# Network of a two-stream GNN kernel: a step's last quarter behind the next step's first product, and two second-layer products ahead of fourth-layer transposes

## The chip, the cores and the metric

One core of a Trainium2 chip. The metric is the device time of one launch in microseconds; lower is better.

## What is computed

A graph network over 100000 nodes of 64 features and 25000 edges, in float32. The first half gathers and sums weighted messages per node and sends each node's row (192 inputs) through a network of four layers; the second half is two edge convolutions with a batch norm each. The change touches the four-layer network alone:

```python
h = jnp.concatenate([mi, mo, x], axis=1)
for W, b, g, be in ((W1, b1, g1, be1), (W2, b2, g2, be2), (W3, b3, g3, be3), (W4, b4, g4, be4)):
    h = jnp.tanh(_layer_norm(h @ W + b, g, be))
return h          # x1 = x + h
```

## The kernel before, in words

Five engines run programs of their own and meet at semaphores. The kernel goes through its stages one after the other: a pass that stores h @ W1 for all nodes, the message sums that are scattered into that table, **the network** (this case), then the two convolutions and the output.

In the network the 100000 nodes are 25 blocks of 128 partitions x 32 nodes x 64 features. Block 2j + u belongs to stream u (0 or 1) of turn j; there are 14 turns, of which 0 to 11 have a block in both streams, turn 12 one in stream 0 alone, and turn 13 only finishes. A block is worked in four quarters q = 0 to 3, each one PSUM bank of 512 columns: bank 4u + q belongs to quarter q of stream u for the whole network, whatever it holds. For layer l (0 to 3; the product of layer 0 was already made) a quarter goes through these operations; the short names are used in all that follows:

- P(u,l)[q], TensorE, `products` (lines 1393 and 1395): one bias matmul and four pairs of matmuls of the quarter by the layer's weights, into the bank. There is none for l = 0.
- sq(u,l)[q], ScalarE, `squares` (line 1237): squares of the bank, for the variance. For l = 0 it is `first_squares`, fsq (line 1246), from the loaded block.
- rs(u,l)[q], VectorE, `row_sums` (line 870): sums of the squares. For l = 0 it is `first_sums`, fsum (line 879).
- root(u,l), GpSimd, `layer_root`/`first_root` (lines 600 to 608): one over the standard deviation, once for all four quarters, so it waits for rs[3]. It is eleven small operations that wait for each other (one more for l = 0).
- sc(u,l)[q], VectorE, `scale` (line 892): the bank times the root, into SBUF. At l = 0 both inputs are in SBUF.
- T(u,l)[q], TensorE, `transposes` (line 1387): four transposes of the scaled quarter, back into the bank.
- th(u,l)[q], ScalarE, `tanhs` (line 1253): tanh of the bank into SBUF, which P(u,l+1)[q] reads.
- After layer 3: back(u)[q], TensorE, `transposes_back` (line 1387 too), and add(u)[q], VectorE, `add_input` (line 902), which adds x; the block is stored by a DMA of the SP queue, which then also loads the stream's next block.

The layers of one stream are filled in between with those of the other. Every engine works in the fixed order that its `m_turn` writes out; nothing is planned at run time. VectorE's and GpSimd's orders are not touched by the change. VectorE's in a turn j: for each q sc(0,0)[q] and add(0)[q] of the turn before; sc(1,3) of the turn before; for each q rs(0,1)[q], sc(1,0)[q]; add(1) of the turn before; for each q rs(1,1)[q], sc(0,1)[q]; rs(0,2), sc(1,1); rs(1,2), sc(0,2); fsum(0) of the next turn; rs(0,3), sc(1,2); fsum(1) of the next turn; rs(1,3), sc(0,3).

What each instruction waits for stays the same as well: P(u,l)[q] waits for th(u,l-1)[q], T(u,l)[q] for sc(u,l)[q] (at l = 0 also for add(u)[q] of the turn before, which frees the bank), th(u,l)[q] for T(u,l)[q], sq(u,l)[q] for P(u,l)[q]. The turns are run by `by_pairs`, two to an iteration of a hardware loop.

Of the kernel before, what the change touches and what calls it, by code (L numbers as in the profile page):

```python
# [41 lines left out]
Q = 4  # L42
# [24 lines left out]
def wait(eng, sem, value):  # L67

    if isinstance(value, int) and value <= 0:
        return  # L70
    eng.wait_ge(sem, value)


def past(n, k):

    return not isinstance(n, int) or n >= k


def exists(j, u):

    return not isinstance(j, int) or 0 <= j < STREAM[u]
# [7 lines left out]
def final(j, u):  # L89

    return 32 if isinstance(j, int) and 2 * j + u == NB - 1 else 16


def nth(l, j, q):

    return Q * LAYERS * j + Q * l + q + 1


def inner(l, j, q):

    return Q * (LAYERS - 1) * j + Q * (l - 1) + q + 1
# [57 lines left out]
def gnn_kernel(nc, x, src, dst, attr, ew, mlp, conv, out, y_tab, x1_tab, agg_tab):  # L159
    ctx = ExitStack()  # L160
    with ctx:
# [174 lines left out]
        def cols(ap):  # L336
            return ap.rearrange("p (c d) -> p c d", d=D)
# [808 lines left out]
        def _(act):  # L1146
# [82 lines left out]
            act.wait_ge(S["loads_g"], 16 * 4 * LAYERS)  # L1229
            act.wait_ge(S["gain_ready"], 1)  # L1230

            def squares(u, l, j):
                if exists(j, u):
                    for q in range(Q):
                        act.wait_ge(S[f"m_z{u}"], inner(l, j, q))
                        wait(act, S[f"m_zss{u}"], inner(l, j, q) - Q)
                        a.activation(z_sq[u][:, q * SQ:(q + 1) * SQ].rearrange("p (c d) -> p c d", d=D + 1)[:, :, 0:D],  # L1237
                                     cols(psum[4 * u + q][:, :]), ACT.Square)\
                            .then_inc(S[f"m_zsq{u}"], 1)

            def first_squares(u, j):
                if exists(j, u):
                    act.wait_ge(S[f"m_y{u}"], 16 * j + final(j, u))
                    for q in range(Q):
                        wait(act, S[f"m_fss{u}"], Q * (j - 1) + q + 1)
                        a.activation(blk[u][:, q * W:(q + 1) * W], y_in[u][:, q * W:(q + 1) * W], ACT.Square)\
                            .then_inc(S[f"m_fsq{u}"], 1)

            def tanhs(u, l, j):
                if exists(j, u):  # L1250
                    for q in range(Q):
                        act.wait_ge(S[f"m_zt{u}"], nth(l, j, q))
                        a.activation(h_t[u][:, q * W:(q + 1) * W], psum[4 * u + q][:, :], ACT.Tanh,  # L1253
                                     bias=shift[:, l:l + 1], scale=gain_r[:, l:l + 1]).then_inc(S[f"m_h{u}"], 1)

            def m_turn(j, jp):
                tanhs(0, 0, j)
                tanhs(1, 3, j - 1)
                squares(0, 1, j)
                tanhs(1, 0, j)  # L1260
                for l in (1, 2):
                    squares(1, l, j)
                    tanhs(0, l, j)
                    if l == 2:
                        first_squares(0, j + 1)
                    squares(0, l + 1, j)
                    tanhs(1, l, j)
                first_squares(1, j + 1)
                squares(1, 3, j)
                tanhs(0, 3, j)  # L1270

            for u in range(2):
                first_squares(u, 0)
            by_pairs(act, TURNS, m_turn, ahead=3)


# [90 lines left out]
        def _(pe):  # L1367
# [16 lines left out]
            def four(bank, source, q):  # L1384

                for a in range(Q):
                    last = t_.transpose(bank[:, a * 128:(a + 1) * 128],  # L1387
                                        source[:, q * W + a * 128:q * W + (a + 1) * 128], ident[:, :])
                return last

            def layer(bank, source, l, q):

                t_.matmul(bank[:, :], ones3[:, :], b_row[:, l].rearrange("p c d -> p (c d)"), start=True, stop=False)
                for a in range(Q):
                    last = t_.matmul(bank[:, a * 128:(a + 1) * 128],  # L1395
                                     source[:, q * W + a * 128:q * W + (a + 1) * 128], w_blk[:, l, :],
                                     start=False, stop=(a == Q - 1))
                return last
# [49 lines left out]

            pe.wait_ge(S["a_scattered"], 32 * ECOL)

            def products(u, l, j):
                if exists(j, u):
                    for q in range(Q):
                        pe.wait_ge(S[f"m_h{u}"], nth(l - 1, j, q))
                        layer(psum[4 * u + q], h_t[u], l, q).then_inc(S[f"m_z{u}"], 1)

            def transposes(u, l, j):
                if exists(j, u):
                    for q in range(Q):
                        pe.wait_ge(S[f"m_zn{u}"], nth(l, j, q))  # L1460
                        if l == 0 and past(j, 1):
                            pe.wait_ge(S[f"m_out{u}"], Q * (j - 1) + q + 1)
                        four(psum[4 * u + q], z_nrm[u], q).then_inc(S[f"m_zt{u}"], 1)

            def transposes_back(u, j):
                if exists(j, u):
                    for q in range(Q):
                        pe.wait_ge(S[f"m_h{u}"], nth(LAYERS - 1, j, q))
                        four(psum[4 * u + q], h_t[u], q).then_inc(S[f"m_back{u}"], 1)

            def m_turn(j, jp):
                transposes_back(0, j - 1)
                transposes(0, 0, j)
                transposes(1, 3, j - 1)
                products(0, 1, j)
                transposes_back(1, j - 1)
                transposes(1, 0, j)
                for l in (1, 2):
                    products(1, l, j)
                    transposes(0, l, j)  # L1480
                    products(0, l + 1, j)
                    transposes(1, l, j)
                products(1, 3, j)
                transposes(0, 3, j)

            by_pairs(pe, TURNS, m_turn, ahead=3)

            for i in range(2):
# [137 lines left out]
```

## Time and profile before

| | us |
|---|---|
| median of 3 runs | 4327.65 (4327.43 to 4334.49) |
| time of the profiled execution | 4325.27 |
| its span | 4323.5 |
| network within it, first to last transpose | 1382.7 to 2178.5 |
| a full turn of the network | 62.22 |

Over the whole span TensorE is busy for 68%, VectorE for 67%, GpSimd for 64% and ScalarE for 35%; these are averages over stages of quite different limits. In the slices of the network TensorE shows eight tenths and more and a granted clock of nine tenths and more. The profile names an instruction by its line, so P is L1393 and L1395, T and back are both L1387. The timeline view merges an engine's neighbours of one line into a row; "x12" on L1387 is three quarters of four transposes.

### The profile page before, as it was taken

What the parts mean: (1) busy time and instruction counts of PE and PEld (TensorE: products, weight loads), DVE (VectorE), ACT (ScalarE), POOL (GpSimd) and SP (SyncE); (2) the same over time, 40 slices, a digit from 0 to 9 for tenths busy, and PEclk for the clock granted to TensorE, in tenths of its full rate; (3) what the DMA queues carried; (4) which work ended last, traced back from release to release, by engine and by line L of the source; (5) the groups of instructions that cost most, each with busy time, mean ns of one, the idle gap of its engine ahead of it and who ended that gap; (6) DMA issues with size and microseconds to landing.
All of it is one profiled execution on the core that took longest, in us unless ns stands there. A gap on an engine that the chain in (4) does not pass through costs nothing. (4 is left out here: it accounts for less than half of the span.)

```text
span 4323.5 us, 51256 instructions
## 1 busy us (share of the span) xinstructions
PE 2935.7 (68%) x14356; PEld 1948.6 (45%) x14356; DVE 2900.9 (67%) x5869; ACT 1514.5 (35%) x2740; POOL 2747.1 (64%) x3105
## 2 busy tenths in 40 slices
PE   5776544444443888888855665555578878877878
PEld 4554322222222666666644444444544444444612
DVE  8887867767763777776655554444267777777477
ACT  3442111111112666666533333333234444444200
POOL 7775878878875333343367777777677777776000
PEclk8777776776766999999965555555777777777877
DMA  4552222222224345334312222222645555565699
GB/s 155 180 178 55 18 18 18 19 18 18 18 18 97 145 172 192 146 152 183 123 36 39 37 37 37 37 37 37 234 128 125 124 136 126 131 168 151 256 418 387
DMA packets 237999, 497.65 MB, mean 115 GB/s; under 512 B 146097, under 2 KB 146609, under 8 KB 204849
## 3 DMA queue, kind: packets, MB, share of 16 engines
q1 hardware_dynamic: 86536, 431.71, 26.3%
q0 software_dynamic: 150528, 64.35, 15.6%
q8 instruction: 48, 0.79, 0.1%
q14 instruction: 79, 0.64, 0.0%
q10 hardware_dynamic: 808, 0.17, 0.0%
HBM read 302.23 MB, written 193.83 MB: 115 GB/s over the span
## 5 line engine op out<-in xcount | busy, mean ns | idle before, releaser
L661 POOL DMA_INDIRECT agg_tab<-v_buf,to_i x392 | 632.2, 1613 | 186.1 <-issue 127.1
L565 POOL DMA_INDIRECT y_tab<-v_buf,to_i x392 | 625.2, 1595 | 196.5 <-issue 136.4
L1425 PE MATMUL bank<-blk,e_buf 128*64 128x512 f32 x784 | 286.8, 897 | 488.0 <-DVE e_buf L851 488.0
L559 POOL DMA_INDIRECT area<-in_x,end_i x392 | 418.0, 1066 | 124.4 <-issue 120.1
L654 POOL DMA_INDIRECT area<-agg_tab,end_i x392 | 388.1, 990 | 121.5 <-issue 114.2
L654 POOL DMA_INDIRECT area<-x_tab,end_i x392 | 380.8, 971 | 129.4 <-issue 115.2
L1387 PE MATMUL bank<-ident,area 128*128 128x128 f32 x2000 | 283.7, 283 | 159.2 <-DVE area L892 131.5
L1425 PEld LDWEIGHTS bank<-blk,e_buf 128*64 128x64 f32 x784 | 86.3, 202 | 654.0 <-issue 596.9
L1528 PE MATMUL bank<-ident,e_buf 128*128 128x128 f32 x392 | 101.9, 410 | 395.8 <-DVE e_buf L1020 272.4
L1395 PE MATMUL bank<-w_blk,area 128*128 128x128 f32 x2400 | 349.1, 289 | 0.0
L1253 ACT ACTIVATE area<-bank,shift,gain_r 128x512 f32<-128x512 f32 x400 | 293.7, 778 | 104.9 <-PE bank L1387 100.0
L870 DVE TENSOR_REDUCE m_stat<-area 128x8 f32<-128x520 f32 x300 | 207.4, 691 | 174.1 <-ACT area L1237 158.1
L1395 PEld LDWEIGHTS bank<-w_blk,area 128*128 128x128 f32 x2400 | 291.9, 192 | 68.6 <-issue 68.6
L1387 PEld LDWEIGHTS bank<-ident,area 128*128 128x128 f32 x2000 | 222.4, 143 | 210.3 <-DVE area L892 125.6
L1165 ACT ACTIVATE v_buf<-bank 128x256 f32<-128x256 f32 (+1 forms) x296 | 134.1, 453 | 386.4 <-DMA y_tab<-v_buf,to_i 303.6
L828 DVE TENSOR_TENSOR blk<-bank,e_key 128x2048 f32<-128x2048 f32 x98 | 224.1, 2287 | 64.2 <-PE bank L1375 64.2
L1375 PE MATMUL bank<-ident,e_key 128*128 128x128 f32 x1568 | 253.4, 314 | 8.8 <-issue 7.9
L1375 PEld LDWEIGHTS bank<-ident,e_key 128*128 128x128 f32 x1568 | 238.8, 228 | 39.7 <-issue 38.7
L608 POOL TENSOR_SCALAR m_stat<-m_stat 128x32 int32<-128x32 int32 x75 | 19.4, 259 | 371.0 <-DVE m_stat L870 371.0
L1528 PEld LDWEIGHTS bank<-ident,e_buf 128*128 128x128 f32 x392 | 65.0, 203 | 420.2 <-DVE e_buf L1020 286.5
L1165 ACT ACTIVATE col_sums<-bank 128x1 f32 (+1 forms) x98 | 16.8, 171 | 664.3 <-PE bank L1559 398.4
L1237 ACT ACTIVATE area<-bank 128x512 f32<-128x512 f32 x300 | 176.4, 596 | 182.3 <-PE bank L1395 145.0
(224 smaller groups left out, 6816.1 us busy)
## 6 DMA issues: line engine op xcount, KB each, us to landing
agg_tab<-wide SPq DMA_DIRECT2D x52, 992.0 KB, 11.5
area<-y_tab SPq DMA_DIRECT2D x48, 1024.0 KB, 8.1
y_tab<-wide SPq DMA_DIRECT2D x24, 1024.0 KB
area<-in_x SPq DMA_DIRECT2D x24, 1024.0 KB, 6.2
x_tab<-area SPq DMA_DIRECT2D x24, 1024.0 KB, 4.8
blk<-x_tab SPq DMA_DIRECT2D x48, 512.0 KB, 3.7
blk<-agg_tab SPq DMA_DIRECT2D x48, 512.0 KB
y_tab<-wide SPq DMA_DIRECT2D x48, 512.0 KB, 2.7
```

The lines of the kernel that those rows point to most:

```text
L559: g.indirect_dma_start(out=area[0:P, (2 * t + e) * D:(2 * t + e + 1) * D], out_offset=None, in_=x[0:N, :], in_offset=bass.IndirectOffsetOn ...
L565: g.indirect_dma_start(out=y_tab[:, :], out_offset=bass.IndirectOffsetOnAxis(ap=to_i[:, e, t:t + 1], axis=0), in_=vals[:, t // GT % 2, t % ...
L654: g.indirect_dma_start(out=area[0:P, (2 * t + e) * D:(2 * t + e + 1) * D], out_offset=None, in_=(x1_tab if i == 0 else agg_tab[0])[0:N, :] ...
L661: g.indirect_dma_start(out=agg_tab[i][:, :], out_offset=bass.IndirectOffsetOnAxis(ap=to_i[:, 0, t:t + 1], axis=0), in_=vals[:, (i * EG + t ...
L828: v.tensor_tensor(out=a_same[h].rearrange("p (e k) i -> p e k i", e=2), in0=psum[h][0:P, 0:4 * P].unsqueeze(1).unsqueeze(1).to_broadcast([ ...
L870: v.tensor_reduce(out=m_stat[:, u, 0, q * GC:(q + 1) * GC], in_=z_sq[u][:, q * SQ:(q + 1) * SQ].rearrange("p (c d) -> p c d", d=D + 1), ax ...
L1237: a.activation(z_sq[u][:, q * SQ:(q + 1) * SQ].rearrange("p (c d) -> p c d", d=D + 1)[:, :, 0:D], cols(psum[4 * u + q][:, :]), ACT.Square)\
L1253: a.activation(h_t[u][:, q * W:(q + 1) * W], psum[4 * u + q][:, :], ACT.Tanh, bias=shift[:, l:l + 1], scale=gain_r[:, l:l + 1]).then_inc(S ...
L1375: return t_.matmul(bank[0:P, at_c:at_c + P], e_key[:, b, e, k:k + 1].to_broadcast([P, P]), idp, start=True, stop=True)
L1387: last = t_.transpose(bank[:, a * 128:(a + 1) * 128], source[:, q * W + a * 128:q * W + (a + 1) * 128], ident[:, :])
L1395: last = t_.matmul(bank[:, a * 128:(a + 1) * 128], source[:, q * W + a * 128:q * W + (a + 1) * 128], w_blk[:, l, :], start=False, stop=(a ...
L1425: last = t_.matmul(psum[2 + h][e * D:(e + 1) * D, 0:4 * P], hw[:, b, 2 * h + k, 1 - e, :], a_same[h][:, 2 * e + k, :], start=k == 0, stop= ...
```

## The change

ScalarE's and TensorE's `m_turn` are rewritten; `squares`, `tanhs`, `products` and `transposes` get a range of quarters. Nothing is computed differently and no instruction is added or taken away.

```diff
             def m_turn(j, jp):
                 tanhs(0, 0, j)
+                squares(0, 1, j, 0, 2)
                 tanhs(1, 3, j - 1)
-                squares(0, 1, j)
-                tanhs(1, 0, j)
-                for l in (1, 2):
-                    squares(1, l, j)
-                    tanhs(0, l, j)
-                    if l == 2:
-                        first_squares(0, j + 1)
-                    squares(0, l + 1, j)
-                    tanhs(1, l, j)
-                first_squares(1, j + 1)
-                squares(1, 3, j)
-                tanhs(0, 3, j)
+                squares(0, 1, j, 2, Q)
+                tanhs(1, 0, j, 0, Q - 1)
+                for u, l in ((1, 1), (0, 2), (1, 2), (0, 3), (1, 3)):
+                    if l == 3:
+                        first_squares(u, j + 1)
+                    squares(u, l, j, 0, 1)
+                    tanhs(u, l - 1, j, Q - 1, Q)
+                    squares(u, l, j, 1, Q)
+                    tanhs(1 - u, l - 1 + u, j, 0, Q if l - 1 + u == 3 else Q - 1)
...
             def m_turn(j, jp):
                 transposes_back(0, j - 1)
                 transposes(0, 0, j)
+                products(0, 1, j, 0, 2)
                 transposes(1, 3, j - 1)
-                products(0, 1, j)
+                products(0, 1, j, 2, Q)
                 transposes_back(1, j - 1)
-                transposes(1, 0, j)
-                for l in (1, 2):
-                    products(1, l, j)
-                    transposes(0, l, j)
-                    products(0, l + 1, j)
-                    transposes(1, l, j)
-                products(1, 3, j)
-                transposes(0, 3, j)
+                transposes(1, 0, j, 0, Q - 1)
+                for u, l in ((1, 1), (0, 2), (1, 2), (0, 3), (1, 3)):
+                    products(u, l, j, 0, 1)
+                    transposes(u, l - 1, j, Q - 1, Q)
+                    products(u, l, j, 1, Q)
+                    transposes(1 - u, l - 1 + u, j, 0, Q if l - 1 + u == 3 else Q - 1)
```

So on both engines two things move. (a) In each of the five steps (1,1), (0,2), (1,2), (0,3), (1,3) the last quarter T(u,l-1)[3] is no longer the end of the transposes before, but comes behind P(u,l)[0]; on ScalarE th(u,l-1)[3] comes behind sq(u,l)[0], and at l = 3 also behind the four first squares of the next turn, which used to come after it. Only T(0,3) keeps its four quarters together. (b) At the head of the turn P(0,1)[0] and P(0,1)[1] come ahead of T(1,3) of the turn before, where all of P(0,1) came behind it; on ScalarE sq(0,1)[0] and [1] come ahead of th(1,3).

## Rows read from the trace of the kernel before

**Rows 1.** Busy time of each engine in one full turn (columns: PE, PEld, DVE, ACT, POOL)

```profile
1654.22:1716.44 62.22, 55.14 (x377) 42.23 (x376) 44.92 (x72) 40.98 (x65) 24.13 (x91) 1.00 0.44 167
```

**Rows 2.** Who waited for whom within the network, 1380 to 2180 us

```profile
PE bank L1387 <- DVE area L892: 131.5, 111, 59.0
PE bank L1387 <- DVE area L902: 27.6, 47, 1.0
```

**Rows 3.** Timeline of TensorE over one turn: start, length, line, tiles, count, idle before

```profile
1641.96 2.42 PE L1387 MATMUL bank<-ident,area 128*128 128x128 f32 x16 [0.96 <-DVE area L902]
...
1660.90 0.38 PE L1393 MATMUL bank<-b_row,ones 3*128 3x512 bf16 x1
...
1665.11 0.38 PE L1393 MATMUL bank<-b_row,ones 3*128 3x512 bf16 x1
...
1666.42 1.47 PE L1387 MATMUL bank<-ident,area 128*128 128x128 f32 x12
1668.60 0.66 PE L1387 MATMUL bank<-ident,area 128*128 128x128 f32 x4 [0.71 <-DVE area L892]
1669.19 0.38 PE L1393 MATMUL bank<-b_row,ones 3*128 3x512 bf16 x1
...
1677.94 0.66 PE L1387 MATMUL bank<-ident,area 128*128 128x128 f32 x4 [0.54 <-DVE area L892]
1678.53 0.38 PE L1393 MATMUL bank<-b_row,ones 3*128 3x512 bf16 x1
...
1687.27 2.84 PE L1387 MATMUL bank<-ident,area 128*128 128x128 f32 x24 [0.54 <-DVE area L892]
...
1692.81 3.05 PE L1387 MATMUL bank<-ident,area 128*128 128x128 f32 x20 [0.54 <-DVE area L902]
1695.79 0.38 PE L1393 MATMUL bank<-b_row,ones 3*128 3x512 bf16 x1
...
1706.53 0.38 PE L1393 MATMUL bank<-b_row,ones 3*128 3x512 bf16 x1
...
1714.83 0.38 PE L1393 MATMUL bank<-b_row,ones 3*128 3x512 bf16 x1
```

**Rows 4.** Timeline of ScalarE from sq(1,2)[3] to th(1,2)[3] of the same turn

```profile
1666.62 0.60 ACT L1237 ACTIVATE area<-bank 128x512 f32<-128x512 f32 x1 [0.81 <-PE bank L1395]
1667.12 2.96 ACT L1253 ACTIVATE area<-bank,shift,gain_r 128x512 f32<-128x512 f32 x4
1669.97 2.18 ACT L1246 ACTIVATE blk<-area 128x512 f32<-128x512 f32 x4
1672.05 1.07 ACT L1237 ACTIVATE area<-bank 128x512 f32<-128x512 f32 x2
...
1678.63 0.78 ACT L1253 ACTIVATE area<-bank,shift,gain_r 128x512 f32<-128x512 f32 x1 [0.42 <-PE bank L1387]
```

**Rows 5.** Timeline of VectorE: add(1), rs(1,2)[3], sc(0,2)[3], fsum(0), and a lone stream

```profile
1641.13 2.48 DVE L902 TENSOR_TENSOR area<-bank,area 128x512 f32<-128x512 f32 x4
...
1667.25 0.69 DVE L870 TENSOR_REDUCE m_stat<-area 128x8 f32<-128x520 f32 x1
1667.87 0.68 DVE L892 TENSOR_TENSOR area<-bank,m_stat 128x512 f32<-128x512 f32 x1
1670.62 2.46 DVE L879 TENSOR_REDUCE m_first<-blk 128x8 f32<-128x512 f32 x4 [2.08 <-ACT blk L1246]
...
2151.80 0.69 DVE L870 TENSOR_REDUCE m_stat<-area 128x8 f32<-128x520 f32 x1 [0.71 <-ACT area L1237]
2156.17 2.48 DVE L892 TENSOR_TENSOR area<-bank,m_stat 128x512 f32<-128x512 f32 x4 [3.68 <-POOL m_stat L603]
```

**Rows 6.** Timeline of GpSimd: first and last operation of root(1,3)

```profile
1686.82 0.22 POOL L608 TENSOR_SCALAR m_stat<-m_stat 128x32 int32<-128x32 int32 x1 [0.33 <-DVE m_stat L870]
...
1691.46 0.80 POOL L603 TENSOR_TENSOR m_stat<-m_stat 128x32 f32<-128x32 f32 x1
```

**Rows 7.** The SP queue: issue of the next block of stream 0

```profile
1693.14 0.43 SPq L326 DMA_DIRECT2D area<-y_tab  x1
```

More of the change, by code:

```diff
@@ L1230, in _, with squares @@
             act.wait_ge(S["gain_ready"], 1)
-            def squares(u, l, j):
+            def squares(u, l, j, first=0, end=Q):
                 if exists(j, u):
-                    for q in range(Q):
+                    for q in range(first, end):
                         act.wait_ge(S[f"m_z{u}"], inner(l, j, q))
@@ L1247, in first_squares, with tanhs @@
                             .then_inc(S[f"m_fsq{u}"], 1)
-            def tanhs(u, l, j):
+            def tanhs(u, l, j, first=0, end=Q):
                 if exists(j, u):
-                    for q in range(Q):
+                    for q in range(first, end):
                         act.wait_ge(S[f"m_zt{u}"], nth(l, j, q))
@@ L1449, in _, with products, transposes @@
             pe.wait_ge(S["a_scattered"], 32 * ECOL)
-            def products(u, l, j):
+            def products(u, l, j, first=0, end=Q):
                 if exists(j, u):
-                    for q in range(Q):
+                    for q in range(first, end):
                         pe.wait_ge(S[f"m_h{u}"], nth(l - 1, j, q))
                         layer(psum[4 * u + q], h_t[u], l, q).then_inc(S[f"m_z{u}"], 1)
-            def transposes(u, l, j):
+            def transposes(u, l, j, first=0, end=Q):
                 if exists(j, u):
-                    for q in range(Q):
+                    for q in range(first, end):
                         pe.wait_ge(S[f"m_zn{u}"], nth(l, j, q))
```

## The prediction

> **What bounds the kernel now.** I read the busy time by windows first, to find the stage of the change: it is the network alone, 795 us of the span. There a full turn lasts 62.22 us, in which TensorE is busy for 55.1, VectorE for 44.9, ScalarE for 41.0 and GpSimd for 24.1, at a granted clock of 1.00, that is 2.4 GHz [rows 1]. So TensorE sets the pace, and its 7 us of gaps per turn are what an order can give back. The list of waits says what ends them: sc (L892) and add (L902), both VectorE [rows 2]; of the 131.5 us one entry of 59.0 is the wait for the network's first data, which leaves 72.5 + 27.6 = 100 us of gaps. The timeline gives their place, and each turn looks like the last (the marks of two turns lie 62.22 apart). A turn falls into these pieces, from P(u,l)[0] to the next step's P[0] [rows 3]:
> - (0,2), (1,2): 8.29 each (1660.90 to 1669.19). Here T(0,2)[0] to [2] run in a block and [3] waits 0.71 us for sc(0,2)[3].
> - (0,3): 9.34 (1669.19 to 1678.53). Every T(1,2) waits for VectorE, which had to do the four fsum first.
> - (1,3): 8.74 to T(0,3)[3] at 1687.27, paced in the same way.
> - head: 27.56, from T(0,3)[3] at 1687.27 to P(0,2)[0] at 1714.83. P(0,1)[0] starts at 1695.79, P(1,1)[0] at 1706.53.
>
> **Durations.** P to P is 1.40 (1660.90 to 1665.11 is three), P to T 1.31 (1665.11 to 1666.42), T to T in a block 0.44 (x12 take 1.47, x24 take 2.84), T to P 0.59 (1668.60 to 1669.19) [rows 3]. After a start of P, its sq starts 1.51 later (1665.11 to 1666.62); ScalarE goes from a sq to a th in 0.50, from th to th in 0.67 (my reading of a row of four; the x4 row also holds a wait), over four fsq in 2.08, and th starts 0.69 after its T (1677.94 to 1678.63) [rows 3, 4]. rs starts 0.63 after its sq, sc 0.61 after that, T at the earliest 0.73 after its sc [rows 3 to 5]. From rs[3] to the first sc of that root it is 4.37 where nothing else is in the way (2151.80 to 2156.17) [rows 5].
>
> **(a) The last quarter behind a product.** TensorE from P(u,l)[0] = 0: T[3] 1.31, P[1] 1.90, P[2] 3.30, P[3] 4.71, the other stream's T[0] 6.02, [1] 6.46, [2] 6.90, next P[0] 7.49. The work is the same, the 0.7 us wait is covered by P[0]: sc[3] starts at 4.71 + 1.51 + 0.63 + 0.61 = 7.46, its T may start at 8.19, and now it is due only at 7.5 + 1.31 = 8.8. Three loops must each fit. *Next P[0] needs th[0] of that stream*: sq[3] at 4.71 + 1.51 = 6.22, th[0] 6.72, its end 0.78 later, and a hand-off. No row shows a P that was held by a th for longer than an ordinary gap; sq to rs takes 0.03 beyond the squares' length and sc to T 0.05, so I take 0.06, and bound it by 0 and 0.2. This gives **7.56**, with 7.49 and 7.70 as ends. *The root*: before, sc[3] was done at 6.97 + 0.68 and the next rs[0] had to wait until 8.29 + 1.51 + 0.63, 2.8 us, and the root ran under that. Now rs(u,l)[0] comes early, and what is late next is the root: rs[3] to sc[0] 4.37, then sc, rs, sc, rs, sc, rs to the next rs[3], 5 x 0.61 = 3.0, so 7.4. It fits with 0.1 to spare, and VectorE waits a microsecond in front of sc[0] at no cost, since T[0] comes only at 6.0. *TensorE itself*: 7.49. So each plain step gives 8.29 - 7.56 = 0.73.
>
> At (0,3) th(0,2)[3] now stands behind four fsq and sq(0,3)[0]. From P(0,3)[0] = 0: th[0] starts at -0.84, th[2] at 0.50, fsq at 1.17, sq[0] 3.25, th[3] 3.75, ends 4.53 and is handed on at 4.6. P(0,3)[3], which waits for it, is due at 4.71: covered, with a tenth to spare; if it came late, P[3] and all behind it would move by as much. fsum starts 0.65 after fsq, at 1.82, four of them at 0.60, then rs, sc in turns at 0.60: sc(1,2)[0] at 4.8, [2] 7.2, [3] 8.4. T(1,2)[2] can start at 7.94, P(1,3)[0] 0.59 later: **8.53** for 9.34, a gain of 0.81. Step (1,3): th(1,2)[2] starts at 0.11, fsq at 0.78, as far behind P[0] as 1669.97 is behind 1669.19 [rows 3, 4], so VectorE's chain of fsum, rs and sc is what it was: T(0,3)[3] at 8.75, gain 0.
>
> **(b) Two products ahead of T(1,3).** In the marks of rows 3, T(0,0)[3] starts at 1692.81, held by add(0), and nothing before it moves. P(0,1)[0] can start at 1693.40 and not at 1695.79: it fills the time in which T(1,3) waited for sc(1,3) (x20 of T take 2.98 to the next P where five blocks of 0.44 and one 0.15 do). P[1] 1694.81, T(1,3) 1696.12 to 1697.44, P[2] 1698.03, P[3] 1699.44, against 1700.00 before. Its sq 1700.95, rs 1701.58, sc(1,0)[3] 1702.19, add(1)[0] 1702.79. T(1,0)[0] starts 0.83 after that (1641.13 to 1641.96 in the turn before [rows 3, 5]): 1703.62, then at 0.60 each behind add: [2] 1704.82. P(1,1)[0] 1705.41, and one step of 7.57 on P(0,2)[0]: 1712.98 against 1714.83. back(1) now comes later than before relative to P(0,1), and costs nothing: VectorE is at add(1) only at 1702.79, back(1)[0] runs at 1700.75. The head gives **1.85**, of which (b) is near 0.6 and the rest (a).
>
> **Queues moved past.** No DMA moves within SP's order; the loads follow add and T(0,0). The next block of stream 0 is asked for at 1693.14 [rows 7] and its fsq comes some 39 us later; 4 us less of that costs nothing. The stores and the clearing of later tables ride in the same queue, the turn's DMA share is 0.44 [rows 1].
>
> **Sum.** Per turn 0.73 + 0.73 + 0.81 + 0 + 1.85 = 4.12, so 58.1 for 62.2. Turns 0 to 11 have both streams; turn 0 has no head with a turn before but gains the same wait at each of its steps, so I count 12 x 4.12 = 49.4. Turn 12 has one stream; TensorE's work there hangs together behind each root, and I give it 0. 4325.27 - 49.4 = 4275.9 in the profiled execution's own time, 0.05% under the median of the runs, by which it would be 2.4 more. I say 4276. What lies behind the network starts when the last store has landed, so it moves as a whole.
>
> **Rivals.** *(1) Half the gain.* A hand-off or a boundary T-P costs 0.3 to 0.4 more where it was never the limit, and steps come out near 7.9: 0.39 for each of three, 0.5 at (0,3), 0.6 + 0.2 in the head, 2.5 a turn: 4295. For it: three loops lie within 0.15 of each other, so small errors all count one way. Against: each term was read at the same neighbours. *(2) The root is drawn out: slower.* root(1,3) takes from 1686.82 to 1692.26, 5.44 us, while VectorE runs sc(0,0) beside it, which reads both its inputs from SBUF [rows 6]; a plain root takes about 3.5 of the 4.37 from rs[3] to sc[0] [rows 5]. If the roots of plain steps, which now set when sc starts, were as long as root(1,3), the root's loop would be 7.4 + 1.9 = 9.3, over 8.29. The two plain steps and the one in the head would lose 1.0 each where the other pieces keep 1.4: 1.6 a turn more, 4344. It decides from a plain root of 4.4 us on. Against it: from layer 1 on sc reads a bank and not two tiles of data, and rs reads one tile. The Trainium skill has a rule for the long one (SBUF — State Buffer, SBUF: two separate sides): a VectorE operation with two SBUF inputs takes the port pair that it shares with GpSimd's reads for its whole length, and the other one stands still. root(1,3) agrees with it by its 5.44. By the rule this rival would need the root itself, the SBUF half of sc's inputs beside a bank, to count as such an input. *(3) The first squares hold P[3].* If fsq ran at its full length 0.62 and not 0.52, th(0,2)[3] would be 0.4 late, P(0,3)[3] 0.3, and half a microsecond a turn is lost: 4282, inside the forecast's range. *(4) It does nothing*: gaps covered by P[0] come back at the next wait of VectorE's, as at (1,3), everywhere: 4326. Against it, VectorE is idle 17 us a turn and waited for sq, that is for TensorE.
>
> **How the numbers follow.** About 0.2% is what a measurement of this kernel can tell from no change. Forecast, with (3): 0.65. (1): 0.22, faster too. (2): 0.06, slower. (4): 0.05. Some 0.02 for what I do not see. Lower end: every plain step at 7.49 and a little more at (0,3), 0.5 a turn more: 4270, and 5 for the runs' own spread, 4265. Upper end: rival (1) with the spread, 4298. Faster 0.89, same 0.05, slower 0.06.
>
> **What would show it.** In the profile after: marks of two turns 58.1 apart; steps (0,2) and (1,2) of 7.56, (0,3) of 8.5, (1,3) still 8.75 to T(0,3)[3]; no TensorE wait of 0.70 for L892; VectorE waiting for GpSimd (L603) about 1 us at each plain step; TensorE busy above 94% of a turn. Wrong, if steps are above 8, if GpSimd's operations of the plain steps come out at double length, or if P(0,3)[3] waits for L1253.

## The result, and the profile after

The changed kernel takes 4272.25 us (median of 4 runs, 4265.19 to 4279.01), the kernel before 4327.54 (4 runs); the ratio is 0.9871, 95% interval 0.9854 to 0.9889. The forecast was 4276. The profiled execution took 4272.89 us, its span is 4271.1. In the changed kernel TensorE's lines are two lower: P is L1391 and L1393, T and back are L1385.

Busy time of each engine in one full turn of the changed kernel, from P(1,2)[0] to the same mark one turn later (columns as in [rows 1]):

```profile
1641.52:1699.28 57.76, 53.56 (x378) 42.07 (x377) 44.68 (x74) 40.22 (x65) 23.93 (x90) 1.00 0.47 179
```

A turn takes 57.76 us for 62.22 at the same clock of 1.00, with the same instructions (a count that differs by one or two is the window's edge or a missing record). Its list of waits, within 1380 to 2130 us, has these entries of VectorE and TensorE:

```profile
PE bank L1385 <- DVE area L892: 95.4, 51, 58.5
DVE area L892 <- POOL m_stat L603: 31.7, 29, 3.7
PE bank L1385 <- DVE area L902: 27.6, 47, 1.0
PEld bank L1391 <- ACT area L1253: 8.6, 37, 0.3
```

Without the first wait of the stage the L892 entry is 36.9 us where it was 72.5 [rows 2]; the 27.6 for L902, the pacing of T(0,0) and T(1,0) by add, has not moved. What has grown is VectorE's wait for GpSimd, 31.7 us in 29 waits for 8.6 in 3, and the wait of a product's first weight load (PEld) for a tanh, 8.6 us in 37 waits for 1.9 in 11.

The timeline of TensorE in the changed kernel, first from P(1,2)[0] on, then the head of the next turn:

```profile
1641.52 0.39 PE L1391 MATMUL bank<-b_row,ones 3*128 3x512 bf16 x1
...
1642.83 0.60 PE L1385 MATMUL bank<-ident,area 128*128 128x128 f32 x4
1643.36 0.38 PE L1391 MATMUL bank<-b_row,ones 3*128 3x512 bf16 x1
...
1646.17 0.39 PE L1391 MATMUL bank<-b_row,ones 3*128 3x512 bf16 x1
...
1647.48 1.60 PE L1385 MATMUL bank<-ident,area 128*128 128x128 f32 x12
1649.02 0.38 PE L1391 MATMUL bank<-b_row,ones 3*128 3x512 bf16 x1
...
1650.33 0.60 PE L1385 MATMUL bank<-ident,area 128*128 128x128 f32 x4
...
1653.67 0.39 PE L1391 MATMUL bank<-b_row,ones 3*128 3x512 bf16 x1
...
1656.96 0.66 PE L1385 MATMUL bank<-ident,area 128*128 128x128 f32 x4 [0.54 <-DVE area L892]
1657.55 0.38 PE L1391 MATMUL bank<-b_row,ones 3*128 3x512 bf16 x1
...
1666.30 2.84 PE L1385 MATMUL bank<-ident,area 128*128 128x128 f32 x24 [0.54 <-DVE area L892]
...
1671.82 0.66 PE L1385 MATMUL bank<-ident,area 128*128 128x128 f32 x4 [0.54 <-DVE area L902]
1672.41 0.39 PE L1391 MATMUL bank<-b_row,ones 3*128 3x512 bf16 x1
...
1682.55 1.82 PE L1385 MATMUL bank<-ident,area 128*128 128x128 f32 x12 [0.96 <-DVE area L902]
1684.31 0.38 PE L1391 MATMUL bank<-b_row,ones 3*128 3x512 bf16 x1
...
1691.79 0.39 PE L1391 MATMUL bank<-b_row,ones 3*128 3x512 bf16 x1
```

The pieces of the turn are read off the marks, against those of [rows 3]:

| piece | before | forecast | after |
|---|---|---|---|
| (0,2), (1,2), each | 8.29 | 7.56 | 7.49 and 7.50 |
| (0,3), to P(1,3)[0] | 9.34 | 8.53 | 8.53 |
| (1,3), to T(0,3)[3] | 8.74 | 8.75 | 8.75 |
| head, to P(0,2)[0] | 27.56 | 25.71 | 25.49 |
| turn | 62.22 | 58.11 | 57.76 |

T(0,2)[3] at 1650.33 follows P(0,3)[0] with no wait, where it waited 0.71. VectorE and GpSimd in the changed kernel, around the step (1,2) from 1641.52, are these, rs(0,2)[3] with sc(1,1)[3] and its root first:

```profile
1640.83 0.69 DVE L870 TENSOR_REDUCE m_stat<-area 128x8 f32<-128x520 f32 x1
1641.44 0.68 DVE L892 TENSOR_TENSOR area<-bank,m_stat 128x512 f32<-128x512 f32 x1
1643.66 0.69 DVE L870 TENSOR_REDUCE m_stat<-area 128x8 f32<-128x520 f32 x1 [1.54 <-ACT area L1237]
1645.29 0.69 DVE L892 TENSOR_TENSOR area<-bank,m_stat 128x512 f32<-128x512 f32 x1 [0.93 <-POOL m_stat L603]
```

```profile
1641.72 0.22 POOL L608 TENSOR_SCALAR m_stat<-m_stat 128x32 int32<-128x32 int32 x1 [3.97 <-DVE m_stat L870]
1642.02 0.57 POOL L603 TENSOR_TENSOR m_stat<-m_stat 128x32 f32<-128x32 f32 x2
...
1644.91 0.25 POOL L603 TENSOR_TENSOR m_stat<-m_stat 128x32 f32<-128x32 f32 x1
```

The root runs from 1641.72 to 1645.16, 3.44 us and not the 5.44 of [rows 6]. From rs(0,2)[3] to sc(0,2)[0] it is 4.46 here, and from rs(1,1)[3] to sc(1,1)[0] in the next turn 4.36, for the 4.37 of the lone stream [rows 5]. VectorE's wait in front of rs[0] has become 1.54, and 0.93 stand in front of sc[0]. In the kernel before it waited 2.78 in front of rs(1,2)[0]:

```profile
1663.04 0.70 DVE L870 TENSOR_REDUCE m_stat<-area 128x8 f32<-128x520 f32 x1 [2.78 <-ACT area L1237]
```

ScalarE in the changed kernel, th(0,2)[0] to [2] at the end of the step (1,2), and th(0,2)[3] behind the first squares in the step (0,3):

```profile
1648.18 2.11 ACT L1253 ACTIVATE area<-bank,shift,gain_r 128x512 f32<-128x512 f32 x3
...
1652.72 0.80 ACT L1253 ACTIVATE area<-bank,shift,gain_r 128x512 f32<-128x512 f32 x1
```

### The profile page after: what moved, and what is told of

It reads as the page before. It is cut to its first block and busy times, and to the rows that moved or that the text cites. A ratio compares the mean times of both kernels' runs of the same rounds, so it can differ in the third digit from the quotient of the medians.

```text
span 4271.1 us, 51256 instructions
## 1 busy us (share of the span) xinstructions
PE 2917.9 (68%) x14356; PEld 1944.9 (46%) x14356; DVE 2899.3 (68%) x5869; ACT 1505.3 (35%) x2740; POOL 2748.5 (64%) x3105
## 5 line engine op out<-in xcount | busy, mean ns | idle before, releaser
L1385 PE MATMUL bank<-ident,area 128*128 128x128 f32 x2000 | 275.1, 280 | 123.1 <-DVE area L892 95.4
L1393 PE MATMUL bank<-w_blk,area 128*128 128x128 f32 x2400 | 349.3, 289 | 0.0
L1393 PEld LDWEIGHTS bank<-w_blk,area 128*128 128x128 f32 x2400 | 292.0, 192 | 68.5 <-issue 68.5
L1385 PEld LDWEIGHTS bank<-ident,area 128*128 128x128 f32 x2000 | 226.1, 144 | 152.5 <-DVE area L892 68.3
L1556 PE MATMUL bank<-msg,same 128*128 128x64 f32 x1568 | 236.0, 314 | 0.0
```

Of the source, the lines that this page charges most:

```text
L1385: last = t_.transpose(bank[:, a * 128:(a + 1) * 128], source[:, q * W + a * 128:q * W + (a + 1) * 128], ident[:, :])
L1393: last = t_.matmul(bank[:, a * 128:(a + 1) * 128], source[:, q * W + a * 128:q * W + (a + 1) * 128], w_blk[:, l, :], start=False, stop=(a ...
L1556: last = t_.matmul(psum[6][0:P, k * D:(k + 1) * D], same[:, b, k // 2 * 2 + j, k % 2 * P:(k % 2 + 1) * P], msg[:, b, k // 2 * 2 + j, :], s ...
```

## The experiments

The time of the whole kernel moves from run to run by more than some of these effects, so each run is read by the network in its profile, from the start of the first T row (the x16 row with a wait near 58 us) to that of the x32 row, which begins with T(0,3) of turn 12, and by the length of a turn between two x24 rows, which begin with T(0,3)[3]. The network is 790.40 us before (1382.72 to 2173.12) and 736.80 after (1383.47 to 2120.27): 53.6 less. The ratios of the head, the steps, the last tanh and the spread sums are against 19 further runs of the kernel before, with a median of 4324.09 us.

**The head alone.** The kernel before with part (b), on both engines:

```diff
                 transposes(0, 0, j)
+                products(0, 1, j, 0, 2)
                 transposes(1, 3, j - 1)
-                products(0, 1, j)
+                products(0, 1, j, 2, Q)
...
                 tanhs(0, 0, j)
+                squares(0, 1, j, 0, 2)
                 tanhs(1, 3, j - 1)
-                squares(0, 1, j)
+                squares(0, 1, j, 2, Q)
```

> The kernel before with part (b) alone: P(0,1)[0] and [1] ahead of T(1,3), sq(0,1)[0] and [1] ahead of th(1,3). My theory: P(0,1)[3] ends 0.62 us earlier, and what hangs on it (rs(0,1)[3], sc(1,0)[3], add(1), T(1,0)) by as much; the steps stay at 8.29, 9.34 and 8.74. A turn of 61.6, about 7 us in all: 4320. Rival A, the parts only work together (the head's gain is caught by the next step's wait): a turn of 62.2, 4327. Rival B, most of the gain is in the head, where TensorE no longer waits for four scales of T(1,3): a turn below 60.5, under 4307.

Measured: 4320.75 us, ratio 0.9989 (0.9980 to 0.9999); network 782.40, a turn of 61.59 between these rows:

```profile
1625.87 2.90 PE L1388 MATMUL bank<-ident,area 128*128 128x128 f32 x24 [0.55 <-DVE area L892]
...
1687.46 2.84 PE L1388 MATMUL bank<-ident,area 128*128 128x128 f32 x24 [0.54 <-DVE area L892]
```

So (b) gives 0.63 a turn and 8.0 us in the network, and it gives it alone. Both rivals fall.

**The steps alone.** The changed kernel with the head in the old order:

```diff
                 transposes(0, 0, j)
-                products(0, 1, j, 0, 2)
                 transposes(1, 3, j - 1)
-                products(0, 1, j, 2, Q)
+                products(0, 1, j)
...
                 tanhs(0, 0, j)
-                squares(0, 1, j, 0, 2)
                 tanhs(1, 3, j - 1)
-                squares(0, 1, j, 2, Q)
+                squares(0, 1, j)
```

> The changed kernel without part (b): the head of the turn in the old order, the last quarter of each step behind a product. My theory: steps of 7.50, 7.50, 8.53 and 8.75 as in the changed kernel, head 0.62 longer, a turn of 58.4, 4280. Rival A: also 4280 or a little above. Rival B: a turn near 60 and 4300.

Measured: 4280.29 us, ratio 0.9893 (0.9877 to 0.9910); network 744.84.

```profile
1610.07 2.91 PE L1384 MATMUL bank<-ident,area 128*128 128x128 f32 x24 [0.54 <-DVE area L892]
...
1668.48 2.84 PE L1384 MATMUL bank<-ident,area 128*128 128x128 f32 x24 [0.54 <-DVE area L892]
```

A turn of 58.41. The steps give 45.6 us (790.4 - 744.8), the head 8.0, together the 53.6 that the whole change gives. The parts add up. So they do without the turns at the ends, over the ten turns 1 to 10: 38.2 and 6.3 us for 44.4.

**The last tanh ahead of the first squares.** At l = 3 ScalarE keeps the old order of th(u,2)[3] and fsq:

```diff
                     if l == 3:
+                        tanhs(u, l - 1, j, Q - 1, Q)
                         first_squares(u, j + 1)
                     squares(u, l, j, 0, 1)
-                    tanhs(u, l - 1, j, Q - 1, Q)
+                    if l < 3:
+                        tanhs(u, l - 1, j, Q - 1, Q)
```

> The changed kernel, but at the steps (0,3) and (1,3) ScalarE does th(u,2)[3] ahead of the four first squares, as the kernel before did, and not behind them. My theory: those steps are paced by a chain of fsq, fsum, rs and sc that starts at the first fsq. th[3] must wait for its T at 1.31 + 0.69 = 2.0 us into the step, so the first fsq starts at 2.67 and not at 1.17 and 0.78: 1.5 us more at (0,3), 1.9 at (1,3). A turn of 61.2, 4313. Rival: ScalarE is busy for two thirds only, and an order on it costs nothing, or the early th[3] even helps P[3]: 4272 or below.

Measured: 4319.03 us, ratio 0.9987 (0.9977 to 0.9997); network 776.52, 39.7 more than in the changed kernel. ScalarE and then TensorE at the step (0,3), which starts with P(0,3)[0] at 1662.62:

```profile
1664.57 0.78 ACT L1253 ACTIVATE area<-bank,shift,gain_r 128x512 f32<-128x512 f32 x1 [0.68 <-PE bank L1387]
1665.25 2.18 ACT L1246 ACTIVATE blk<-area 128x512 f32<-128x512 f32 x4
```

```profile
1662.62 0.39 PE L1393 MATMUL bank<-b_row,ones 3*128 3x512 bf16 x1
...
1672.60 0.38 PE L1393 MATMUL bank<-b_row,ones 3*128 3x512 bf16 x1
...
1683.20 0.98 PE L1387 MATMUL bank<-ident,area 128*128 128x128 f32 x7 [0.54 <-DVE area L892]
```

The first fsq stands 2.63 us into the step, the step is 9.98 and (1,3) 10.60, where 10.0 and 10.6 were expected. A turn takes 61.05 for 57.76: 3.3 of the 4.46 us that the change gives a turn, three quarters, hang on this one place, which looks like a detail of it: fsq must not stand behind a tanh that waits for a transpose. ScalarE is idle for a third of the turn all the while.

Four of the turns take 61.9 and not 61.05, some 3.4 of the 39.7 us, and there the granted clock is lower. In the one from 1744.24 on it has a mean of 0.77 from 1743 to 1750, that is partly 1.2 GHz, after TensorE was busy for 2.09 of the 4.00 us from 1739 to 1743; over the changed kernel's full turns it is 1.00. Why it falls in this run was not tried.

**A longer root, before and after.** In both kernels the root of layers 1 and 2 repeats one product three times more:

```diff
-                step(times(z, y, t))
+                for _ in range(4 if long else 1):
+                    step(times(z, y, t))
...
-                    inv_std(m_stat[:, u, :, :], S[f"m_rstd{u}"], False)
+                    inv_std(m_stat[:, u, :, :], S[f"m_rstd{u}"], False, l < 3)
```

> The kernel before, with three more operations that repeat a product (same result) in the root of layers 1 and 2, about 0.32 us each, 0.95 together. My theory: before the change the root had cover. From rs(1,1)[3] to sc(1,1)[0] there are 4.69 us in a plain step where 4.37 are needed, and what sc[0] is late by fades, as VectorE then waits 0.2 less in front of each rs. A turn of 62.3 for 62.22, and some 2 us in the lone turn 12: network 793 for 790. Rival: the root was near the limit before as well, and 0.6 us of it show at each of two steps a turn: 63.4, network 806.

> The same three operations in the changed kernel. My theory: here the root's loop, 4.37 + 3.0, is as long as the step of 7.5 but for a tenth, so 0.95 more makes it 8.35, and the two plain steps (0,2) and (1,2) take about 0.87 more each; the other pieces of the turn have cover for it. A turn of 59.5 for 57.76, network 760 for 737. Rival: VectorE's wait of 0.9 us in front of sc[0] is spare, TensorE alone sets the step, and the turn stays at 57.8.

Measured, one run each, beside runs of the kernel before of 4316.45 (median of 7): 4318.42 in the kernel before, network 794.85; 4284.36 in the changed one, network 759.25. The longer root takes 4.43 us for 3.44, so 0.99 were added and not 0.95. Over the turns 1 to 10 this makes a turn of 62.43 for 62.22 in the kernel before, and 59.46 for 57.79 in the changed one. So the same 0.99 us cost 0.21 a turn before the change and 1.67 after it, and 4.5 against 22.5 us in the network. The waits of L892 for the root show it, the first row of the long root before, the second after:

```profile
1647.38 0.69 DVE L893 TENSOR_TENSOR area<-bank,m_stat 128x512 f32<-128x512 f32 x1 [0.59 <-POOL m_stat L603]
```

```profile
1644.79 0.69 DVE L893 TENSOR_TENSOR area<-bank,m_stat 128x512 f32<-128x512 f32 x1 [1.87 <-POOL m_stat L603]
```

Before, the cover was nearly enough; the fading was over-rated by some 0.1 a step. After, the two plain steps take 8.40 and 8.44 (from P(0,2)[0] at 1631.69 on), 0.91 and 0.94 more, while (0,3) gets 0.19 shorter, 8.34. The root's loop sets the step as soon as it is longer than 7.5, and it had 0.05 to 0.08 us of slack. The wait of 0.93 in front of sc[0] is no slack.

**The first squares and sums spread.** What keeps (0,3) and (1,3) long is the four fsum in front of them, and VectorE has 1.54 and 0.93 us idle in every plain step. So two fsum of the next turn go into each of the four last steps, and the fsq one step earlier, between sq[1], sq[2] and sq[3]. VectorE's new loop, without the loops that it takes the place of and without ScalarE's part:

```diff
...
+                for u, l, uf, at in ((0, 2, 0, 0), (1, 2, 0, 2), (0, 3, 1, 0), (1, 3, 1, 2)):
+                    for q in range(Q):
+                        if q == 0:
+                            first_sums(uf, j + 1, at, at + 1)
+                        row_sums(u, l, j, q)
+                        if q == 0:
+                            first_sums(uf, j + 1, at + 1, at + 2)
+                        scale(1 - u, l - 1 + u, j, q)
...
```

> The changed kernel with the first squares and sums of the next turn spread, two quarters to a step: fsum in VectorE's waits of the steps (0,2) to (1,3), one ahead of rs[0] (1.5 us idle there) and one between rs[0] and sc[0] (0.9 us idle), fsq one step earlier in ScalarE's gaps. My theory: the steps (0,3) and (1,3) are long only because four fsum stand in front of them; spread, (0,3) takes 7.5 as the plain ones, and T(0,3)[3] comes 8.2 into (1,3), when sc(0,3)[3] is done. A turn of 56.2, 19 us less than the changed kernel: 4253. Rival: the two fsum delay rs[0] and sc[0] and with them the root, whose loop has a tenth to spare, so each plain step grows by some 0.3 and the gain is halved or gone: 4262 to 4275.

Measured: 4250.44 us, ratio to the kernel before 0.9822 (0.9806 to 0.9839); network 721.38, a turn of 56.13 (1599.26 to 1655.39). VectorE in the step (0,3), from fsum(1)[0] to sc(1,2)[0]:

```profile
1640.27 0.68 DVE L880 TENSOR_REDUCE m_first<-blk 128x8 f32<-128x512 f32 x1
1641.90 0.69 DVE L871 TENSOR_REDUCE m_stat<-area 128x8 f32<-128x520 f32 x1 [0.95 <-ACT area L1236]
1642.51 0.68 DVE L880 TENSOR_REDUCE m_first<-blk 128x8 f32<-128x512 f32 x1
1643.43 0.69 DVE L893 TENSOR_TENSOR area<-bank,m_stat 128x512 f32<-128x512 f32 x1 [0.24 <-POOL m_stat L604]
```

The step (0,3) takes 7.49 for 8.53 and (1,3) 8.14 for 8.75, and the plain steps stay at 7.49. Both fsum run in what was idle. One stands in the wait for rs[0], the other under the root, and sc[0] still waits 0.24 us: the rival, a delayed root, falls. The network is 15.4 us shorter than in the changed kernel, where 19 were expected. The turns give their part, 1.65 each, but turn 1 took 59.31 us at a granted clock of 0.94 and the next one 56.11 at 1.00: TensorE, busy for 5.34 of the 6 us from 1424 to 1430, was granted 0.82 in the 6 us after that and 0.53 in the next 5.

**A scale ahead in the head.** On top of that, VectorE does sc(0,0)[q + 1] ahead of add(0)[q]:

```diff
-                for q in range(Q):
-                    scale(0, 0, j, q)
+                scale(0, 0, j, 0)
+                for q in range(Q):
+                    if q + 1 < Q:
+                        scale(0, 0, j, q + 1)
                     add_input(0, j - 1, 1 - jp, q)
```

> The changed kernel as it is, once more beside the kernel before and the next one, since the runs of both kernels spread by more than the effects that are told apart here. Network 736.8, turn 57.76 again, ratio to before near 0.988; the spread of the total comes from outside the network.

> The kernel with the first squares and sums spread, and in the head VectorE does sc(0,0)[q + 1] ahead of add(0)[q], so that its wait of 0.66 us for back(0)[0] is filled. My theory: the head's chain is back(0)[0], then eight operations of VectorE at 0.60 and T(1,3) behind them; it ends 0.6 us earlier, a turn of 55.5 for 56.1, network 714 for 721, 7 us less than the spread version. Rival: P(0,1)[0] and [1] already cover the wait for T(1,3), so only P(0,1)[0] moves, by the last add, and TensorE catches up at T(1,0), which waits for add(1): 56.1.

Measured side by side: the changed kernel 4259.52 us, ratio 0.9868 (0.9851 to 0.9884), network 736.30, a turn of 57.76 or 57.77; the new one 4236.00 us, ratio 0.9810 (0.9793 to 0.9826), network 710.07, a turn of 55.52:

```profile
1644.99 2.84 PE L1392 MATMUL bank<-ident,area 128*128 128x128 f32 x24 [0.58 <-DVE area L893]
...
1650.52 0.38 PE L1398 MATMUL bank<-b_row,ones 3*128 3x512 bf16 x1
```

P(0,1)[0] now comes 5.53 us after T(0,3)[3], for 6.11 in the changed kernel, and the 0.6 reaches the end of the turn. The network is 11.3 us shorter than in the spread version, where 7 were expected: the turns explain 7.3 (12 x 0.61). Most of the rest lies in two turns of the spread version's run that had a lower granted clock: its turn 1 was 3.1 us longer than a gain of 0.61 explains, at 0.94 for 1.00, and its turn 12 2.2 longer, at 0.83 for 0.85, while turn 0 was 0.6 shorter. What the full turns show of this order is the 7.3. This version beats both kernels, by 23.5 us the changed one (4259.52 - 4236.00).

## Why the prediction was right, point by point

**The bound.** TensorE's gaps were what the order gave back. No work changed, and what the change gave, 53.6 us in the network, is 52.4 in the span of the profiled executions; the network began 0.75 us later and what lies behind it took 0.45 more.

**(a).** P[0] covers the wait for sc[3], and the three loops meet at 7.4 to 7.5, where 7.4 to 7.56 had been worked out. The term that was mis-sized is T to P, 0.59 by the row 1668.60 to 1669.19 of [rows 3]: that T had just waited. In a block, or alone between two P, it is 0.53 (1642.83 to 1643.36). TensorE's own sum is then 7.37, and P[3] starts at 4.65 and not 4.71. What sets the step is the hand-off, as forecast, at 7.50: P[3] at 4.65, sq 1.51 later, th(0,2)[0] 0.50 later at 1648.18, its length 0.77, and 0.07 to P(0,3)[0] at 1649.02. The 0.07 is the term that no row had shown and that was taken as 0.06. The root's loop ends at the same place in this step, by sc(0,2)[2] at 1647.70, 0.73 to its T and 0.59 to P(0,3)[0]; in the step (0,2) of the next turn it leaves 0.09, and the step is 7.49 all the same. So each of the two plain steps is 0.06 shorter than forecast, and the head 0.22: T(1,0)[0] comes 0.10 earlier, P(1,1)[0] another 0.03, and the step (1,1) is 0.09 shorter. In a turn that makes the 0.35 between 58.11 and 57.76, over 12 turns 4.2 us. The root loop's tenth of slack was 0.05 to 0.08: 0.99 us more of root cost 0.91 and 0.94 in the two steps.

**The step (0,3).** th(0,2)[3] behind four fsq was the risk. The tanh ends at 1653.52 and P(0,3)[3] starts at 1653.67, 4.65 into the step and 1.40 behind P(0,3)[2], without a wait in front: covered by less than the tenth that was forecast, since a hand-off takes 0.07 of the 0.15. The experiment on ScalarE's order shows that the alternative costs 39.7 us in the network. The prediction saw in it only a risk. It was also what made the gain at (0,3) possible: with the tanh first that step takes 9.98, more than the 9.34 before the change, and (1,3) grows from 8.75 to 10.60.

**(b)** was put at 0.6 a turn and gave 0.63.

**The ends of the network.** The lone turn was put at 0, and twelve turns were counted. 12 x 4.46 is 53.5 of the 53.6, but that is partly luck. By the starts of T(0,3)[3], turn 0 gave 3.98 us, the ten turns after it 44.37, turn 11 3.95 and turn 12, with its lone stream, 1.30. That turn 0 gives less has a reason: (b) acts in the heads of turns 1 to 12 and not in that of turn 0. So its 0.6 belongs into turn 12, but turn 12 also differs from run to run: it took 51.32 us before at a granted clock of 0.83, 50.02 after at 0.86, 49.92 with the head alone at 0.85, and 52.40 with the steps alone at 0.83. What (b) and what the clock gave there was not told apart.

**The rivals.** (1) fell by the steps. (2), the drawn-out root, fell by the 3.44 us above. The rule of the Trainium skill on the port pair that VectorE shares with GpSimd (SBUF — State Buffer, SBUF: two separate sides) lets a VectorE operation with two SBUF inputs and a GpSimd operation that reads SBUF block each other. The trace agrees with it at the one root that runs beside scales of two SBUF tiles, root(1,3): it takes 5.44 us in the changed kernel too (1665.84 to 1671.28). Whether sc's small second input draws out an operation can be seen at the first root of stream 0 in the changed kernel, which runs beside scales of layer 2 all along, VectorE first:

```profile
1653.83 0.68 DVE L892 TENSOR_TENSOR area<-bank,m_stat 128x512 f32<-128x512 f32 x1
...
1656.22 0.68 DVE L892 TENSOR_TENSOR area<-bank,m_stat 128x512 f32<-128x512 f32 x1
```

```profile
1654.21 0.57 POOL L603 TENSOR_TENSOR m_first<-m_first 128x32 f32<-128x32 f32 x2
...
1655.80 0.90 POOL L603 TENSOR_TENSOR m_first<-m_first 128x32 f32<-128x32 f32 x3
```

The pair takes 0.57 and the three 0.90, as in the plain root with little beside it; in root(1,3) of the kernel before the same pair takes 1.13. So such a scale does not count. The kernel before had shown this already: at 1673.99 the pair took 0.57 beside scales of layer 2, so this rival could have been settled ahead of the change. (3), fsq at full length, did not come: four take 2.08 to the next instruction. (4) fell by the ratio.

**What failed among the signs**: TensorE was to be busy above 94% of the turn and is at 53.56 of 57.76, 93%. The forecast had kept the 55.1 us of before, but busy time fell by 1.6 with the same instructions. A group of transposes behind a wait counts 0.66 and one without 0.60, which is part of that; the rest was not taken apart. Gaps and marks are the safer signs.

## What to carry to other kernels

Where an engine waits for the last piece of a group while the first piece of the next group could already go, let one item of the next group past, and then add up every loop through the other engines again, since what used to run under the wait (here the root) has lost its cover and may be the next bound. Look at what an in-order engine does first at such a place: an item that nothing waits for urgently, but on which a chain of another engine starts (the first squares), must not stand behind one that waits. Read durations beside a wait and without one as two different terms.

## What was not expected of the hardware

The time outside the network, the same instructions in all kernels, differs between executions by as much as small changes give. The network's first transpose starts between 1370.8 us (the changed kernel the second time) and 1385.1 (the head alone), and from the start of the last T row of turn 12 to the end it takes 2148.7 to 2156.8. The network itself is the same within 0.5 us in the changed kernel's two profiles (736.80, 736.30), and its full turns within 0.1. The kernel before took 4327.5, 4324.1 and 4316.5 us on three occasions, so kernels are to be compared on one occasion and by their stage. Within the network single turns at the ends, and four turns of one experiment, came out 0.8 to 3 us longer than in other runs, at a lower granted clock. A comparison by full turns at 1.00 leaves that out. What moves the message sums ahead of the network by 14 us was not tried and stays open.
